# FP4 feed-forward: constants of x added on GpSimd, the inverse-scale factor folded into the product, statistics ahead of the scaling of h

### What is the reference?

```python
BLOCK = 16
_GRID = jnp.array([0.0, 0.5, 1.0, 1.5, 2.0, 3.0, 4.0, 6.0])
_MID = jnp.array([0.25, 0.75, 1.25, 1.75, 2.5, 3.5, 5.0])

def fp4_quant_dequant(x):
    xb = x.reshape(shape[:-1] + (shape[-1] // BLOCK, BLOCK))
    scale = jnp.max(jnp.abs(xb), axis=-1, keepdims=True) / 6.0
    scale = jnp.maximum(scale, 1e-12)
    xn = xb / scale
    idx = jnp.searchsorted(_MID, jnp.abs(xn))
    return (_GRID[idx] * jnp.sign(xn) * scale).reshape(shape)
...
    gate = fp4_linear(x, w_gate)      # 128 -> 352
    y = fp4_linear(x, w_up)           # 128 -> 352
    h = jax.nn.silu(gate) * y
    return fp4_linear(h, w_down)      # 352 -> 128
...
x = _layernorm(x + _L1_ffn_ref(x, w_gate, w_up, w_down))
```

### Which lines change?

The addition of the constant to x leaves VectorE from round 2 on and is done by GpSimd, in a new instruction ahead of the subtraction, and the same constant is taken off again by the next one. The small product of the inverse scales with 1 - 2^-23 goes; the factor is the scalar of a `scalar_tensor_tensor` that multiplies x, or h, by the inverse scales. On VectorE the statistics of round r - 2 come ahead of the scaling of h of round r - 1. The semaphore counts follow.

```diff
         if step == 3:
-            v.tensor_tensor(inv[:], inv[:], limits[:, 1, 0:blocks], ALU.mult).then_inc(done, 1)
+            v.scalar_tensor_tensor(xn[:].rearrange("p (b k) -> p b k", k=BK), per_block(inv, blocks), HALF_ULP_DOWN, x, ALU.mult, ALU.mult).then_inc(done, 1)
         if step == 4:
-            v.tensor_tensor(xn[:].rearrange("p (b k) -> p b k", k=BK), x, per_block(inv, blocks), ALU.mult).then_inc(done, 1)
+            v.tensor_scalar(magic[:].bitcast(I32), xn[:].bitcast(I32), EXPONENT, None, ALU.bitwise_and).then_inc(done, 1)
...
         def x_round(r):
 
-            pool.wait_ge(x_chain, 7 * (r + 1))
+            xn, magic = qx["xn"][0], qx["magic"][0]
+            if r > 1:
+                pool.wait_ge(x_magic_ok, 2 * r + 2)
+                nc.gpsimd.tensor_tensor(xn[:], xn[:], magic[:], ALU.add).then_inc(x_sum, 1)
+                pool.wait_ge(x_sum, r - 1)
+            else:
+                pool.wait_ge(x_chain, 6 * (r + 1))
             if not starts(r):
                 pool.wait_ge(x_turned, r)
-            xn, magic = qx["xn"][0], qx["magic"][0]
             nc.gpsimd.tensor_tensor(xn[:], xn[:], magic[:], ALU.subtract).then_inc(pool_x, 1)
...
                 if exists(r + 2):
-                    x_measure(r + 2, (range(0, 1), range(1, 6), (), ())[t])
+                    x_measure(r + 2, (range(0, 1), range(1, 5), (), ())[t])
                 if t == 1 and exists(r - 1):
                     h_add(r - 1, 1 - par)
             if exists(r):
                 h_measure(r, par, range(0, 1))
-            if exists(r + 2):
-                x_add(r + 2)
+            if exists(r - 2):
+                statistics(r - 2)
             if exists(r - 1):
                 h_scale(r - 1, 1 - par)
-            if exists(r - 2):
-                statistics(r - 2)
             if exists(r):
-                h_measure(r, par, range(1, 6))
+                h_measure(r, par, range(1, 5))
```

More of the change, by code:

```diff
@@ L1745, in per_block, with fp4_scales @@
     return t[:].unsqueeze(2).to_broadcast([P, blocks, BK])
-def fp4_scales(nc, dve, done, base, q, blocks, x, limits, i=0, steps=range(7)):
+def fp4_scales(nc, dve, done, base, q, blocks, x, limits, i=0, steps=range(6)):
     v, amax, inv, scale, xn, magic = nc.vector, q["amax"], q["inv"], q["scale"][i], q["xn"][i], q["magic"][i]
@@ L1756, in fp4_scales @@
         if step == 1:
-            v.scalar_tensor_tensor(scale[:], amax[:], 1.0 / 6.0, limits[:, 0, 0:blocks], ALU.mult, ALU.max).then_inc(done, 1)
+            v.scalar_tensor_tensor(scale[:], amax[:], 1.0 / 6.0, limits[:, 0:blocks], ALU.mult, ALU.max).then_inc(done, 1)
         if step == 2:
@@ L1760, in fp4_scales @@
         if step == 3:
-            v.tensor_tensor(inv[:], inv[:], limits[:, 1, 0:blocks], ALU.mult).then_inc(done, 1)
+            v.scalar_tensor_tensor(xn[:].rearrange("p (b k) -> p b k", k=BK), per_block(inv, blocks), HALF_ULP_DOWN, x, ALU.mult, ALU.mult).then_inc(done, 1)
         if step == 4:
-            v.tensor_tensor(xn[:].rearrange("p (b k) -> p b k", k=BK), x, per_block(inv, blocks), ALU.mult).then_inc(done, 1)
+            v.tensor_scalar(magic[:].bitcast(I32), xn[:].bitcast(I32), EXPONENT, None, ALU.bitwise_and).then_inc(done, 1)
         if step == 5:
-            v.tensor_scalar(magic[:].bitcast(I32), xn[:].bitcast(I32), EXPONENT, None, ALU.bitwise_and).then_inc(done, 1)
-        if step == 6:
             v.tensor_scalar(magic[:], magic[:], 1.0, MAGIC, ALU.max, ALU.mult).then_inc(done, 1)
@@ L1773, in fp4_ffn @@
     ps_g, ps_u, ps_x, ps_t, ps_d = banks
-    limits = small(2, HB_)
+    limits = small(HB_)
     cst = small(3, QT)
@@ L1797, in fp4_ffn @@
              "h_chain", "x_magic_ok", "h_magic_ok", "h_q", "h_hat_ok", "h_turned", "hT_ok", "down_ps", "f_chain", "f_var_ok",
-             "f_pool", "f_rstd_ok", "y_f_ok", "limits_ok")
+             "f_pool", "f_rstd_ok", "y_f_ok", "limits_ok", "x_sum")
     (weights_in, consts, w_zeroed, w_chain, w_turned, wT_ok,
@@ L1801, in fp4_ffn @@
      h_chain, x_magic_ok, h_magic_ok, h_q, h_hat_ok, h_turned, hT_ok, down_ps, f_chain, var_ok,
-     pool_f, rstd_ok, y_ok, limits_ok) = (sem(n) for n in names)
+     pool_f, rstd_ok, y_ok, limits_ok, x_sum) = (sem(n) for n in names)
     y_out = [sem(f"y_f_out{par}") for par in range(2)]
@@ L1811, in fp4_ffn @@
     exists = lambda r: 0 <= r < QROUNDS
+    x_steps = lambda r: 5 * r + min(r, 2)
     def sync(sp):
@@ L1833, in constants @@
     def constants(pool):
-        nc.gpsimd.memset(limits[:, 0], 1e-12).then_inc(limits_ok, 1)
-        nc.gpsimd.memset(limits[:, 1], HALF_ULP_DOWN).then_inc(limits_ok, 1)
+        nc.gpsimd.memset(limits[:], 1e-12).then_inc(limits_ok, 1)
         nc.gpsimd.memset(cst[:, 0], EPS).then_inc(consts, 1)
@@ L1862, in h_round @@
         def h_round(r, par):
-            pool.wait_ge(h_chain, 7 * (r + 1))
+            pool.wait_ge(h_chain, 6 * (r + 1))
             xn, magic = qh["xn"][par], qh["magic"][par]
@@ L1895, in x_magic @@
         def x_magic(r):
-            act.wait_ge(x_chain, 7 * r + 6)
+            act.wait_ge(x_chain, x_steps(r) + 5)
             magic = qx["magic"][0]
@@ L1902, in h_magic @@
         def h_magic(r, par):
-            act.wait_ge(h_chain, 7 * r + 6)
+            act.wait_ge(h_chain, 6 * r + 5)
             magic = qh["magic"][par]
@@ L1975, in weights, with x_measure @@
             return
+        dve.wait_ge(w_chain, 6)
+        nc.vector.tensor_tensor(qw["xn"][0][:], qw["xn"][0][:], qw["magic"][0][:], ALU.add).then_inc(w_chain, 1)
         dve.wait_ge(w_chain, 7)
-        nc.vector.tensor_tensor(qw["xn"][0][:], qw["xn"][0][:], qw["magic"][0][:], ALU.add).then_inc(w_chain, 1)
+        nc.vector.tensor_tensor(qw["xn"][0][:], qw["xn"][0][:], qw["magic"][0][:], ALU.subtract).then_inc(w_chain, 1)
         dve.wait_ge(w_chain, 8)
-        nc.vector.tensor_tensor(qw["xn"][0][:], qw["xn"][0][:], qw["magic"][0][:], ALU.subtract).then_inc(w_chain, 1)
-        dve.wait_ge(w_chain, 9)
         nc.vector.tensor_tensor(blocks(w_raw), blocks(qw["xn"][0]), per_block(qw["scale"][0], WB), ALU.mult).then_inc(w_chain, 1)
     def vector(dve, part):
-        def x_measure(r, steps=range(7)):
+        def x_measure(r, steps):
             if not starts(r) and 1 in steps:
@@ L1988, in x_measure @@
                 dve.wait_ge(x_done, QT // TPB * (r + 1))
-            fp4_scales(nc, dve, x_chain, 7 * r, qx, XB_, x_all[:, bass.ds(r * QT, QT), :].rearrange("p t (b k) -> p (t b) k", k=BK),
+            fp4_scales(nc, dve, x_chain, x_steps(r), qx, XB_, x_all[:, bass.ds(r * QT, QT), :].rearrange("p t (b k) -> p (t b) k", k=BK),
                        limits, steps=steps)
@@ L2002, in vector @@
         if part == "first x":
-            dve.wait_ge(limits_ok, 2)
-            x_measure(0, range(6))
+            dve.wait_ge(limits_ok, 1)
+            x_measure(0, range(5))
             return
@@ L2009, in vector @@
         if part == "second x":
-            x_measure(1, range(6))
+            x_measure(1, range(5))
             return
@@ L2023, in h_measure @@
                 dve.wait_ge(h_ok, (r + 1) * QT)
-            fp4_scales(nc, dve, h_chain, 7 * r, qh, HB_, h[:].rearrange("p (b k) -> p b k", k=BK), limits, par, steps)
+            fp4_scales(nc, dve, h_chain, 6 * r, qh, HB_, h[:].rearrange("p (b k) -> p b k", k=BK), limits, par, steps)
         def h_scale(r, par):
@@ L2112, in tensor @@
         turn_x(0)
-        pe.wait_ge(w_chain, 10)
+        pe.wait_ge(w_chain, 9)
         for m in range(2):
```

### What did one profiled run look like?

One profiled execution on the slowest core, in us unless ns is written; L12 is line 12 of the kernel. 1 busy time (PEld: TensorE's weight loads), 2 busy tenths in 40 slices (PEclk: granted clock), 3 DMA queues, 4 the chain that ended last, 5 costly groups with the idle time before them and its releaser, 6 DMA issues. The chain is left out here.

```text
span 2416.0 us, 62276 instructions
## 1 busy us (share of the span) xinstructions
PE 2159.8 (89%) x23041; PEld 1469.9 (61%) x23041; DVE 2008.1 (83%) x4692; ACT 1856.1 (77%) x5081; POOL 1511.2 (63%) x1153
## 2 busy tenths in 40 slices
PE   6999999999999999998984799999999999767786
PEld 3666666666666666657983466666666666435554
DVE  4777777777777877765686999999999999989995
ACT  4778777778777777774664699999999999735553
POOL 3343433443433455541377799999999999855663
PEclk9999999999999999998997899999999999878888
DMA  3011011111000011022325688888888898600000
GB/s 95 20 24 24 18 21 24 22 24 24 19 21 20 13 25 28 21 73 84 93 84 145 138 190 190 189 189 189 190 190 190 187 194 184 145 10 14 18 18 22
DMA packets 216943, 203.40 MB, mean 84 GB/s; under 512 B 79649, under 2 KB 145730, under 8 KB 216642
## 3 DMA queue, kind: packets, MB, share of 16 engines
q1 hardware_dynamic: 212546, 191.02, 35.2%
q0 software_dynamic: 4096, 8.40, 1.2%
HBM read 167.38 MB, written 31.98 MB: 83 GB/s over the span
## 5 line engine op out<-in xcount | busy, mean ns | idle before, releaser
L1270 POOL TENSOR_TENSOR hs<-hs,c_rep 128x1024 f32<-128x1024 f32 x256 | 601.7, 2373 | 27.6 <-DVE hs L1484 27.4
L1484 DVE TENSOR_TENSOR_SCAN hs<-decay,ps_bx 128x1024 f32<-128x1024 f32 x256 | 576.0, 2271 | 1.2 <-PE ps_bx L1643 0.6
L518 ACT ACTIVATE probs<-neg_s,neg_max 128x256 f32<-128x256 f32 x1024 | 511.9, 502 | 67.2 <-DVE neg_max L609 66.8
L609 DVE CUSTOM_DVE_ANT_0 neg_s<-clipped,ps_rel 128x256 f32<-128x256 f32 x1024 | 369.0, 417 | 167.8 <-DVE clipped L598 138.8
L1405 ACT ACTIVATE decay<-rep,a_sb 128x255 f32<-128x255 f32 x1024 | 431.8, 498 | 30.4 <-DVE hs L1484 26.4
L526 ACT COPY probsT<-ps_T 128x512 f32<-128x512 f32 x512 | 294.8, 576 | 163.4 <-PE ps_T L771 163.4
L598 DVE TENSOR_SCALAR clipped<-ps_qk 128x1024 f32<-128x1024 f32 x256 | 312.1, 1219 | 88.7 <-PE ps_qk L747 83.9
L1643 PE MATMUL ps_bx<-ident_s,w_bx 128*128 128x128 f32 x2048 | 278.2, 280 | 102.7 <-DVE hs L1484 40.1
L1643 PEld LDWEIGHTS ps_bx<-ident_s,w_bx 128*128 128x128 f32 x2048 | 234.5, 143 | 150.9 <-DVE hs L1484 63.5
L747 PE MATMUL ps_qk<-kT,arena 64*128 64x256 f32 x2048 | 293.2, 405 | 5.5 <-DVE clipped L598 3.5
L758 PE MATMUL ps_rel<-rel_sb,arena 64*32 64x256 f32 x8192 | 281.5, 383 | 6.0 <-POOL arena L422 6.0
(11 more groups left out here) (263 smaller groups left out, 3847.5 us busy)
## 6 DMA issues: line engine op xcount, KB each, us to landing
rep<-d_dram SPq DMA_DIRECT2D x128, 1024.0 KB, 7.8
q_c<-q_dram SPq DMA_DIRECT2D x512, 8.0 KB
d_dram<-delta SPq DMA_DIRECT2D x64, 128.0 KB, 2.7
rows_by_expert<-cum SPq DMA_DIRECT2D x20, 256.0 KB, 2.3
rows<-rows_by_expert SPq DMA_DIRECT2D x20, 256.0 KB
outputs_by_expert<-y_st SPq DMA_DIRECT2D x20, 256.0 KB, 2.3
arena<-in_moe_packed_w SPq DMA_DIRECT2D x1, 4624.0 KB, 15.1
x_st<-in_attn_x SPq DMA_DIRECT2D x32, 128.0 KB, 2.1
```

What stands on the lines that cost most here:

```text
L518: last = nc.scalar.activation(probs[:, u % 2, n], neg_s[:, u % 2, n], ACT.Exp, scale=-1.0, bias=neg_max[:, u % 2, n:n + 1], accum_out=row_ ...
L609: last = nc.vector.tensor_tensor_reduce(out=neg_s[:, u % 2, n], in0=clipped[:, u % 4, hh, c], in1=ps_rel[:, c, hh], scale=-1.0, scalar=3.0 ...
L1270: nc.gpsimd.tensor_tensor(hs[:, g % HB], hs[:, g % HB], c_rep[:, q % 3].unsqueeze(1).to_broadcast([P, CT, L]), ALU.mult).then_inc(prod_ok, 1)
L1484: nc.vector.tensor_tensor_scan(hs[:, g % HB].rearrange("p j t -> p (j t)"), decay[:, g % 4].rearrange("p j t -> p (j t)"), ps_bx[:, g % 2] ...
```

### How fast was the old version?

| what | value |
|---|---|
| time, median of 3 runs | 2417.49 us (2414.39 to 2418.12) |
| time of the profiled execution | 2417.76 us |
| its span | 2416.0 us |
| busy in the whole span: PE, VectorE, ScalarE, GpSimd | 89%, 83%, 77%, 63% |
| busy from 2146 to 2355 us (most of the rounds): PE | 162.02 of 209.00 us |
| the same: VectorE | 198.78 of 209.00 us |
| the same: ScalarE, GpSimd | 105.46 us, 121.44 us |
| constant added to h (L2000), start in two rounds running | 2334.48 us and 2349.71 us, 15.23 us apart |
| factor on the inverse scales (L1761), mean of one, h and x | 281 ns, 193 ns |
| power on GpSimd (L1874), min / median / max of 16 | 1007 / 2362 / 2367 ns |
| clamped scale of h (L1757), min / median / max of 16 | 215 / 217 / 1315 ns |

### Did it help?

The edit cost 0.54% of the run time.

The changed kernel takes 2429.36 us (median of 5 runs, 2429.15 to 2429.96), the kernel before 2417.3 us beside it (5 runs, 2412.93 to 2418.12): a ratio of 1.0054, 95% interval 1.0042 to 1.0065. The profiled execution has a span of 2427.5 us against 2416.0 us. So the change costs half a per cent, though it takes 1.8 us of instructions a round off the engine that sets the pace.

What follows compares the result with a forecast made beforehand. VectorE was taken to set the pace in the middle rounds. Eleven rounds at 0.5 to 1.15 us more, 5 to 13 us, less some 3 us, made about 8 us slower: 2425 us, from 2411 to 2434.

Steps and rivals of the forecast that it cites:

- VectorE sets the pace in the middle rounds: Middle rounds before the change: VectorE is busy for 198.78 of 209.00 us, and a round takes 15.23 us.
- The addition of x on VectorE ends as GpSimd's subtraction of h does: Middle rounds before the change: x's addition takes 1.37 us, half of it waiting for GpSimd.
- The scaling starts near 6.2 us after h's addition instead of 5.35: VectorE's scaling of h: GpSimd finishes h at 4.9 us, then adds to x for 1.27 us before scaling starts.
- The clamped scale takes 1.31 us in every round: Small product opening h's measuring: unshielded by the statistics, it waits for x's subtraction, 1.31 us against 0.22.
- The next sum through power and normalization, 16.4 us a round: From h's addition to the next: 15.7 us through scaling, products and addition; about 16.4 us through power and normalization.
- Eleven rounds at 0.5 to 1.15 us more: Middle of the block: the longer rounds add 5 to 13 us in all.
- Some 3 us back in the last rounds from the earlier statistics: Last rounds: statistics ahead of the scaling save some 3 us, set against the 5 to 13 us.
- half a microsecond shed: VectorE, each round: dropping the small products takes some 0.5 us off it.
- the later power: GpSimd's power: it comes later, and ScalarE's normalization and the constant of h wait behind it; no separate size given.

### Why was the prediction right, and where steps were off?

The main cause: VectorE and GpSimd shut each other out while both read operands from SBUF, and the change puts more of their work face to face. GpSimd's new addition of x starts as its subtraction of h ends, ahead of VectorE's scaling of h, and holds it; the scaling holds GpSimd's subtraction of x, that one holds VectorE's clamped scale of h, and VectorE's large product holds the small operations for the power, so that ScalarE makes the constant of h late. The number that shows it: a round in the middle of the block takes 16.37 us instead of 15.22; with the addition back on VectorE and all else kept, 15.67; with the addition left out and a fill in its place that lasts as long (1.26 us) but reads nothing, 15.75. So some 0.6 of the 1.15 us come of the new addition shutting out VectorE; the rest goes with the other two parts of the change, each of which costs time without the addition too, as told below. On VectorE between 2200 and 2350 us the scaling went from 1.61 to 2.22 us, the clamped scale from 0.22 to 1.27 us, and 0.74 us a round of waiting for ScalarE came in, against 1.80 us of instructions that went.

The Trainium skill, in "SBUF — State Buffer", section "Who interferes with whom", states that a VectorE instruction with two inputs in SBUF contends with a GpSimd instruction that reads SBUF, not with one that only writes it, and that the order of issue decides who blocks. The traces agree on both: 2.67 us for a scaling issued 0.08 us behind the addition, 1.59 us for one that ran beside the fill.

Step by step:

- VectorE sets the pace in the middle rounds. That was half of it, since a second way through the round was as long already. In the kernel before, ScalarE ended the constant of h at 2258.32 us, 0.05 us before VectorE began the addition that needs it (2258.37 us), and the margin was 0.05 to 0.06 us in the other middle rounds too:

```profile
2256.84 1.48 ACT L1905 ACTIVATE w_bx<-w_bx,ffn_small 128x1408 f32<-128x1408 f32 x1
```

  What VectorE shed could therefore not shorten a round unless the row through GpSimd's power and ScalarE got shorter too. That the 1.8 us shed a round would be of no use was right: VectorE was busy for 2007.7 us after, 2008.1 us before.
- The addition of x on VectorE ends as GpSimd's subtraction of h does. It was misread: in the kernel before it ends 0.56 us later (2263.80 us against 2263.24). That half of its 1.37 us was waiting stands all the same; the shortest of its 16 took 0.67 us.
- The scaling starts near 6.2 us after h's addition instead of 5.35, because GpSimd's addition goes first. Right: the addition ran from 4.85 to 6.1 us, and the scaling, issued at 5.6 us, took 2.01 us instead of 1.61.
- The clamped scale takes 1.31 us in every round, as in the round without statistics. Right: 1.27 us in the mean. But with the statistics put back behind the scaling it took 0.22 us again and the kernel still 2428.93 us, so in the full change this hold doesn't set the round; the row through the power does.
- The next sum through power and normalization, 16.4 us a round, against 15.7 us through VectorE alone. 16.37 us was measured, with VectorE idle for 0.95 us ahead of h's addition for want of ScalarE in seven of nine rounds. VectorE's own row, the round less that wait, comes to about 15.4 us, against the 15.7 predicted.
- Eleven rounds at 0.5 to 1.15 us more, 5 to 13 us, less 3 us, "about 8". The rounds cost 12.6 us, the top of it: the longer of the two ways holds. The sum as written gives 2 to 10 us, so the 8 stand for 11 us in the rounds, which the prediction doesn't account for.
- Some 3 us back in the last rounds from the earlier statistics: this term was wrong, and in its sign. From h's addition in round 14 to the end 1.4 us were lost. With the statistics ahead, the scaling behind them waits for TensorE, whose product the statistics read. In the five kernels measured with the statistics ahead this stretch took 52.5 to 55.1 us, in the three with them behind the scaling 50.4 to 51.1 us.

The last rounds of the changed kernel on the timeline:

```profile
2380.46 0.89 DVE L2039 BATCH_NORM_STATS2 w_bx<-ps_bs 128x6 f32<-128x128 f32 x4 [1.29 <-PE ps_bs L2109]
...
2383.58 1.01 POOL L1877 TENSOR_TENSOR w_bx<-w_bx,ffn_small 128x4 f32<-128x4 f32 x1
...
2384.21 1.63 DVE L1761 SCALAR_TENSOR_TENSOR w_bx<-w_bx 128x1408 f32<-128x1408 f32 x1
...
2406.72 0.89 DVE L2039 BATCH_NORM_STATS2 w_bx<-ps_bs 128x6 f32<-128x128 f32 x4 [2.66 <-PE ps_bs L2109]
```

- The opening of the block wasn't in the sum: 2.3 us were won there. So it was partly luck that 2429.4 us came where 2425 us had been forecast: 4.4 us too little in the last rounds and 1.6 us too little in the rounds stood against some 2.5 us won ahead of them.
- The fold (the factor taken into the large product) was counted as half a microsecond shed. Put alone into the kernel before, it cost 0.52 us a round (15.74 us, 2420.53 us against 2414.0): the large product gets to its operands 0.11 us ahead of GpSimd's first small operation, which then takes 1.58 us instead of 0.20, and VectorE waits 0.94 us for ScalarE. The prediction had the later power, but not that the fold by itself brings it.
- The statistics ahead of the scaling, alone in the kernel before, cost 0.97 us a round (16.19 us, 2432.43 us against 2414.0).

So the fold and the earlier statistics each cost time by themselves. The addition on GpSimd was tried without the earlier statistics, but not without the fold: with both in, a round took 16.37 us, with the fold alone 15.74. What the addition alone would do wasn't run. The costs don't add, since there are two closed ways through a round, VectorE's own row and the one through the power and ScalarE, and the longer one counts. That the power's lateness could be had out of the way was tried by putting it ahead of GpSimd's work on x: VectorE then no longer waited for ScalarE, but 0.85 us for GpSimd's product and 1.73 us for TensorE, and the kernel took 2438.08 us.

### What carries over to other kernels?

Before moving an elementwise operation from VectorE to GpSimd, mark on the timeline which instructions of the two read SBUF at the same time, and in which order they are issued: what leaves VectorE can come back as instructions that last longer, and busy time doesn't show the difference. Look, too, at how much slack the next longest way through the round has: here it was 0.05 us. An instruction that reads PSUM, like the statistics here, can be worth its place as cover for GpSimd's work. And a shorter row on one engine may change who goes first: a quarter of a microsecond taken off VectorE put a 1.6 us product ahead of a 0.2 us operation that another engine was waiting for.

### What did the runs show of the hardware beyond the expectation?

The exponent mask, which reads a single operand, is held by GpSimd too: 1.99 us instead of 0.89 when issued 0.02 us behind GpSimd's addition of 1.26 us, in the kernel with the power ahead of GpSimd's work on x. It runs at 0.63 ns an element (0.89 us for 1408), where the scaling takes 1.14 ns (1.61 us). The block maxima, which also read one operand but at 1.15 ns an element (1.62 us for 1408), ran beside GpSimd's subtraction of h in every round without a change.

GpSimd's power of four columns, 1.01 us by itself, did not hold VectorE for all of that time: in the last rounds above, a product issued 0.38 us before the power's end took its usual 1.63 us. The same page of the Trainium skill, "SBUF — State Buffer", section "SBUF: two separate sides", has the one that starts first keep the shared ports for the whole instruction; behind this power the trace shows less.
